# First-score pass: query tiles taken at a step of two columns instead of four, maxima stored in 8-byte pieces

## The chip, the cores and the metric

The kernel runs on one core of one Trainium2 chip. The metric is device time in microseconds of one execution, the median of several. TensorE here has two clock levels, 1.2 and 2.4 GHz; the profile gives the granted clock as a share of the full one.

## The reference

Multi-head self-attention over images of 16 batches, 512 channels and 32 x 32 positions, so that S = 1024 tokens, 8 heads, 64 channels a head:

```
xr   = x.reshape(B, C, S).transpose(0, 2, 1)
qkv  = (xr @ w_qkv + b_qkv).reshape(B, S, 8, 192)
q, k, v = split(qkv, 3)
attn = softmax(einsum('bihd,bjhd->bijh', q, k) * 64 ** -0.5, axis=2)   # over j, the keys
out  = einsum('bijh,bjhd->bihd', attn, v).reshape(B, S, 512)
out  = (out @ w_proj + b_proj).transpose(0, 2, 1).reshape(B, C, H, W) + x
```

## The kernel before

Everything on TensorE is computed in float32r, with operands split in a high and a low part where one product isn't exact enough. The work is cut into units: a batch is 8 heads x 8 units = 64 units, 1024 in all. `body(B)` is written out for each engine, and in unit U an engine does its part of several stages that run one behind the other:

- TensorE first makes the transposed scores of this unit: two tiles `st` of 128 keys x 512 queries, each from two matmuls (L471 and L473). The row maximum of each query is subtracted inside the second one: row 0 of `k2` is ones and row 0 of `q2` holds the negated maxima, one for each query column.
- The maxima come from a pass of their own, the first-score pass, six units ahead (`MAX0 = 6`). `first_scores` (L416 to L420) takes 128 queries as the stationary operand (a tile of `q1`) and runs the 1024 keys of `k1` past them in two matmuls of 512 columns, into `s1` (`s` in the trace). VectorE takes the maximum of each row of `s1` (L658) and puts it into one column of `nm`, [128 partitions, 8 tiles].
- Then one group out of the projections (q and k of a later head, L397; v, L413; the output, L397), into `ps_g`.
- Then the products with v of the unit before (L531, L533), into `ps_o`. Once in four units the sums of the exponentials go through two matmuls with ones (L518, L519).

ScalarE computes the exponentials (L592, L595), GpSimd the low part (L760), VectorE sums them (L652, L655), takes the maximum and moves projections out of PSUM.

The maxima have to go from a column per tile (one query a partition) to one row (one query a column). SyncE does this through memory, twice a head, for four tiles at a time, which are half the queries: `store_max(n)` (L254) writes four columns of `nm` into `max_d[n]`, 512 values, and `load_max(n)` (L258) reads these 2 KB as a row of `q2`. The row must come out in the order of the query columns, and a partition's four values must fall where they belong. Before, tile `it` takes the columns `it % 4`, `it % 4 + 4`, ... of its half, so that the four values of a partition belong to four neighbouring queries and are written as one 16-byte piece. In SyncE's order `store_max` stands in units 2 and 6 of a head, `load_max` in units 3 and 7, and TensorE waits for the row (`max_loaded`) ahead of L471 in units 0 and 4. Everything on SyncE is issued in program order, so a wait there holds what stands behind it.

Of the kernel before, what the change touches and what calls it, by code (L numbers as in the profile page):

```python
# [5 lines left out]
def attention_kernel(nc, x, w_qkv, b_qkv, w_proj, b_proj, out):  # L6
    f32, f32r = mybir.dt.float32, mybir.dt.float32r
# [4 lines left out]
    P = 128  # L12
# [6 lines left out]
    HALF = S // NH  # L19
# [45 lines left out]
    def cols(n):  # L65
        return slice(n * HALF, (n + 1) * HALF)
# [36 lines left out]
    with ctx:  # L103
        def sb(name, shape, dt=f32):
            return ctx.enter_context(nc.sbuf_tensor(name, shape, dt))
# [4 lines left out]
        def dram(name, shape):  # L110
            return nc.dram_tensor(name, shape, f32, kind="Internal").ap()
# [3 lines left out]
        max_d = dram("max_d", [NH, HALF])  # L115
# [11 lines left out]
        q1 = [sb(f"q1_{i}", [P, S], f32r) for i in range(2)]  # L127
# [4 lines left out]
        p = sb("p", [P, 4, HALF])  # L132
# [14 lines left out]
        nm = sb("nm", [P, IT], f32r)  # L147
# [15 lines left out]
        s1 = ctx.enter_context(nc.psum_tensor("s1", [P, S], f32))  # L163
# [77 lines left out]
        def _(sp):  # L241
# [9 lines left out]
                             ).then_inc(q2_filled[n], 16)  # L251

            def store_max(n):
                sp.dma_start(max_d[n].rearrange("(p t) -> p t", p=P), nm[:, 4 * n:4 * n + 4].bitcast(f32)  # L254
                             ).then_inc(max_stored[n], 16)

            def load_max(n):
# [53 lines left out]
            fill_q2(0, 0)  # L311
            sp.wait_ge(max_done, 4)
            store_max(0)
            sp.wait_ge(max_stored[0], 16)
            load_max(0)

            def body(B):
                b, at = B.b, B.at
                for U in range(UNITS):
# [9 lines left out]
                    if u == 2 and B.now:  # L329
                        sp.wait_ge(max_done, at(UNITS, 8 * h + 8))  # L330
                        store_max(1)
# [9 lines left out]
                    if u == 6 and B.on(h + 1, HEADS):  # L341
                        sp.wait_ge(max_done, at(UNITS, 8 * (h + 1) + 4))
                        store_max(0)
# [49 lines left out]
        def _(pe):  # L393
# [22 lines left out]

            def first_scores(head, it):
                for n in range(NH):
                    mm = nc.tensor.matmul(s1[:, cols(n)], q1[head % 2][:, it // 4 * HALF + it % 4:(it // 4 + 1) * HALF:4],  # L419
                                          k1[head % 2][:, cols(n)], start=True, stop=True)  # L420
                return mm

# [8 lines left out]
            for m in range(KT):  # L431
                for k in range(KT):
                    mm = nc.tensor.matmul(s1[:, m:m + 1], wp_stage[:, k, m * P:(m + 1) * P], bv[:, k:k + 1],
                                          start=k == 0, stop=k == KT - 1)
# [9 lines left out]
            for it in range(MAX0):  # L444
                if it:
                    pe.wait_ge(max_done, it)
                first_scores(0, it).then_inc(s1_done, 1)
# [4 lines left out]
            def body(B):  # L452
# [3 lines left out]
                for U in range(UNITS):  # L456
# [18 lines left out]
                    if B.on(event := U + MAX0, UNITS):  # L475
                        head, it = divmod(event, IT)
                        if it == 0:
                            pe.wait_ge(moved[head % 2], at(16 * MOVES * HEADS // 2, 16 * MOVES * (head // 2 + 1)))
                        pe.wait_ge(max_done, at(UNITS, event))
                        first_scores(head, it).then_inc(s1_done, 1)  # L480
# [322 lines left out]
```

## Time and profile before

| | |
|---|---|
| median of 3 runs | 4039.3 us (4038.45 to 4039.53) |
| profiled execution, its own time | 4035.91 us |
| its span, first to last instruction | 4034.1 us |
| granted TensorE clock, mean | 0.996 |
| busy, share of the span | PE 97%, weight loads 83%, VectorE 82%, GpSimd 75%, ScalarE 73% |
| DMA engines, q1 | 42.1% of 16 engines' time |

PE is TensorE's matmuls and PEld its weight loads, which run beside the matmuls. A matmul's record of some 390 ns is longer than the distance from one start to the next (some 230 ns), since successive matmuls overlap; the distance between starts is what costs time. SPq is SyncE's issue of DMAs.

### The profile page before, as it was taken

Reading aid. Unit: us, or ns where it says so; the run is one execution under the profiler, and the core shown is the slowest. Engines: PE = TensorE matmul, PEld = TensorE weight load, DVE = VectorE, ACT = ScalarE, POOL = GpSimd, SP = SyncE. Lnnn points to the kernel's source line nnn. Section 1 sums busy time; section 2 is a strip of 40 time slices with the busy share of each in tenths; the row PEclk is TensorE's granted clock in tenths of the full one; section 3 lists DMA queues with packets and bytes.
Section 4 is the critical chain, followed back from the end, with each engine's and each line's share of the span. In section 5 each row is a group of like instructions: output and inputs, shape, how many; then the busy total and the mean of one; then the engine's idle time right before and its main releaser. Section 6 shows DMA issues by size and latency. Waiting matters only on the chain.

```text
span 4034.1 us, 60038 instructions
## 1 busy us (share of the span) xinstructions
PE 3933.0 (97%) x18464; PEld 3355.3 (83%) x18464; DVE 3309.2 (82%) x4442; ACT 2934.7 (73%) x5527; POOL 3008.7 (75%) x2376
## 2 busy tenths in 40 slices
PE   4999999999999999999999999999999999999997
PEld 3878888888888888888888888888888888888885
DVE  3888888888888888888888888888888888888884
ACT  2777777777777777777777777777777777777774
POOL 1787777787777877777777777877778777777775
PEclk9999999999999999999999999999999999999999
DMA  6343443444334444443444434443344444434432
GB/s 185 86 121 106 120 110 106 112 117 127 102 102 114 111 125 115 117 105 100 130 108 118 112 105 112 118 129 100 101 116 111 125 114 113 108 99 130 109 86 71
DMA packets 263375, 453.33 MB, mean 112 GB/s; under 512 B 107920, under 2 KB 118160, under 8 KB 258960
## 3 DMA queue, kind: packets, MB, share of 16 engines
q1 hardware_dynamic: 263056, 449.48, 42.1%
q8 instruction: 150, 2.46, 0.3%
q14 instruction: 169, 1.38, 0.1%
HBM read 206.58 MB, written 41.42 MB: 61 GB/s over the span
## 4 chain that ended last, share of the span: by engine, by line
PE 88%; issue 4%; DVE 3%; ACT 3%; POOL 1%; SPq 1%; DMA 1%; ACTq 0%; POOLq 0%; DVEq 0%
PE ps_g L397 24%; PE s L419 10%; PE ps_o L533 10%; PE ps_o L531 10%; PE st L473 10%; PE st L471 10%; PE ps_g L413 9%; DVE acc L655 2%; PE st L518 1%; PE st L519 1%; ACT p_hl L595 1%; ACT x_h L550 1%; ACT p L592 1%; POOL p_hl L760 1%; DVE stage L734 0%
## 5 line engine op out<-in xcount | busy, mean ns | idle before, releaser
L760 POOL TENSOR_TENSOR p_hl<-p,p_hl 128x512 fp32r<-128x512 f32 x2048 | 2603.7, 1292 | 934.5 <-ACT p_hl L595 933.6
L592 ACT ACTIVATE p<-st 128x512 f32<-128x512 f32 x2048 | 1232.5, 602 | 711.5 <-PE st L473 700.1
L658 DVE TENSOR_REDUCE nm<-s 128x1 fp32r<-128x1024 f32 x1024 | 1250.6, 1221 | 370.2 <-PE s L419 359.3
L655 DVE TENSOR_TENSOR acc<-acc,p 128x512 f32<-128x512 f32 x1792 | 1236.3, 690 | 26.2 <-ACT p_hl L595 0.5
L595 ACT ACTIVATE p_hl<-st 128x512 fp32r<-128x512 f32 x2048 | 1240.8, 606 | 0.0
L531 PE MATMUL ps_o<-p_hl,v_hl 128*128 128x512 f32 x2048 | 801.5, 391 | 4.3 <-POOL p_hl L760 3.6
L473 PE MATMUL st<-q,k 128*128 128x512 f32 x2048 | 803.4, 392 | 0.0
L533 PE MATMUL ps_o<-p_hl,v_hl 128*128 128x512 f32 x2048 | 800.4, 391 | 0.0
L471 PE MATMUL st<-q,k 128*128 128x512 f32 x2048 | 798.3, 390 | 0.4 <-DMA q<-max_d 0.4
L397 PE MATMUL ps_g<-x_h,wq 128*128 128x512 f32 x2016 | 711.6, 393 | 6.6 <-DVE qk_l L636 6.6
L419 PE MATMUL s<-k,q 128*128 128x512 f32 x2048 | 646.4, 396 | 9.4 <-DVE nm L658 9.4
L419 PEld LDWEIGHTS s<-k,q 128*128 128x128 f32 x2048 | 554.9, 309 | 53.8 <-DVE nm L658 13.3
L531 PEld LDWEIGHTS ps_o<-p_hl,v_hl 128*128 128x128 f32 x2048 | 385.2, 188 | 89.0 <-POOL p_hl L760 12.2
L471 PEld LDWEIGHTS st<-q,k 128*128 128x128 f32 x2048 | 384.6, 188 | 83.3 <-issue 1.1
L473 PEld LDWEIGHTS st<-q,k 128*128 128x128 f32 x2048 | 384.8, 188 | 81.1
L397 PEld LDWEIGHTS ps_g<-x_h,wq 128*128 128x128 f32 x2016 | 378.3, 188 | 83.5 <-DVE qk_l L636 11.3
L533 PEld LDWEIGHTS ps_o<-p_hl,v_hl 128*128 128x128 f32 x2048 | 385.3, 188 | 74.4
L413 PE MATMUL ps_g<-wv,x_h 128*128 128x256 f32 x2016 | 404.7, 283 | 0.0
L397 PE MATMUL ps_g<-x_l,wq 128*128 128x512 f32 x1008 | 398.4, 395 | 0.0
L397 PE MATMUL ps_g<-os_hl,wp_h 128*128 128x512 f32 x1024 | 327.3, 401 | 24.9 <-POOL os_hl L776 13.6
L413 PEld LDWEIGHTS ps_g<-wv,x_h 128*128 128x128 f32 x2016 | 332.5, 192 | 0.1
L611 ACT CAST acc_h<-acc 128x512 fp32r<-128x512 f32 x256 | 150.5, 588 | 210.1 <-DVE acc L655 210.1
(78 smaller groups left out, 3699.5 us busy)
## 6 DMA issues: line engine op xcount, KB each, us to landing
wq<-wq_d SPq DMA_DIRECT2D x128, 512.0 KB, 4.5
k<-qk_h SPq DMA_DIRECT2D x256, 256.0 KB, 4.2
wv<-wv_d SPq DMA_DIRECT2D x32, 1024.0 KB, 5.5
q<-qk_h SPq DMA_DIRECT2D x128, 256.0 KB, 3.8
q<-qk_l SPq DMA_DIRECT2D x128, 256.0 KB, 4.9
k<-qk_l SPq DMA_DIRECT2D x128, 256.0 KB, 5.1
q<-q SPq DMA_DIRECT2D x256, 128.0 KB, 4.9
rinv<-rinv_d SPq DMA_DIRECT2D x256, 128.0 KB, 2.8
```

The lines of the kernel that those rows point to most:

```text
L397: mm = nc.tensor.matmul(bank[:], left(i, k), right(j, k), start=e == 0, stop=e == NT - 1)
L413: mm = nc.tensor.matmul(bank[:, tile * 4 * D:(tile + 1) * 4 * D], xs[j][:, k, at:at + P], wv[:, i, k, :], start=e == 0, stop=e == NT - 1)
L419: mm = nc.tensor.matmul(s1[:, cols(n)], q1[head % 2][:, it // 4 * HALF + it % 4:(it // 4 + 1) * HALF:4], k1[head % 2][:, cols(n)], start=T ...
L471: nc.tensor.matmul(st[slot % RING][:], k1[i][:, keys], q1[i][:, cols(n)], start=True, stop=False)
L473: nc.tensor.matmul(st[slot % RING][:], k2[i][:, keys], q2[:, cols(n)], start=False, stop=True).then_inc(st_done, 1)
L531: nc.tensor.matmul(ps_o[:], values, p_h[:, slot, :], start=pair == 0 and e == 0, stop=False)
L533: mm = nc.tensor.matmul(ps_o[:], values, p_l[:, slot, :], start=False, stop=pair == 3 and e == 1)
L592: nc.scalar.activation(p[:, to, :], st[slot % RING][:], ACT.Exp)
L595: nc.scalar.activation(p_h[:, to, :], st[slot % RING][:], ACT.Exp).then_inc(st_free, 1)
L655: nc.vector.tensor_tensor(acc[:], acc[:], probs, ALU.add).then_inc(acc_done, 1)
L658: nc.vector.tensor_reduce(nm[:, it:it + 1], s1[:], AXX, ALU.max, negate=True).then_inc(max_done, 1)
L760: nc.gpsimd.tensor_tensor(p_l[:, to, :], p[:, to, :], p_h[:, to, :].bitcast(f32), ALU.subtract).then_inc(pl_done, 1)
```

## The change

Tile `it` now takes the columns `it % 2`, `it % 2 + 2`, ... of a quarter of the queries (256 columns), instead of `it % 4`, `it % 4 + 4`, ... of a half (512). Four tiles still cover a half. The stationary operand of L419 (L420 after the change) is read at a step of 8 bytes instead of 16. A partition's four maxima now belong to two pairs of neighbouring queries, 256 queries apart, so the store writes two pieces of 8 bytes a partition, 256 pieces instead of 128. The number, order, sizes and waits of the instructions on all five engines stay the same; in the program's order only the form of the store changes, from 128x4 to 128x2x2.

```diff
             def store_max(n):
-                sp.dma_start(max_d[n].rearrange("(p t) -> p t", p=P), nm[:, 4 * n:4 * n + 4].bitcast(f32)
+                sp.dma_start(max_d[n].rearrange("(a p t) -> p a t", a=2, p=P),
+                             nm[:, 4 * n:4 * n + 4].bitcast(f32).rearrange("p (a t) -> p a t", a=2)
                              ).then_inc(max_stored[n], 16)
...
             def first_scores(head, it):
                 for n in range(NH):
-                    mm = nc.tensor.matmul(s1[:, cols(n)], q1[head % 2][:, it // 4 * HALF + it % 4:(it // 4 + 1) * HALF:4],
+                    mm = nc.tensor.matmul(s1[:, cols(n)], q1[head % 2][:, it // 2 * 2 * P + it % 2:(it // 2 + 1) * 2 * P:2],
                                           k1[head % 2][:, cols(n)], start=True, stop=True)
```

## Rows read from the trace of the kernel before

**Rows 1.** The page: span, busy time, and the granted clock in 40 slices.

```profile
span 4034.1 us, 60038 instructions
PE 3933.0 (97%) x18464; PEld 3355.3 (83%) x18464; DVE 3309.2 (82%) x4442; ACT 2934.7 (73%) x5527; POOL 3008.7 (75%) x2376
...
PEclk9999999999999999999999999999999999999999
```

**Rows 2.** Chain that ended last, by line, from 100 to 3950 us.

```profile
by line: PE ps_g L397 24.8%; PE ps_o L533 10.9%; PE ps_o L531 10.9%; PE st L473 10.8%; PE s L419 10.8%; PE st L471 10.7%; PE ps_g L413 9.3%; issue 3.6%; DVE acc L655 1.9%; PE st L518 1.4%; PE st L519 1.4%; ACT p_hl L595 0.9%; ACT x_h L550 0
```

**Rows 3.** Waits of PE, 100 to 3950 us: us in total, times, longest.

```profile
PE ps_g L397 <- DVE qk_l L636: 6.6, 15, 0.7
PE ps_g L397 <- DVE stage L734: 5.9, 14, 0.4
PE st L518 <- DVE acc_l L698: 4.1, 4, 1.2
```

**Rows 4.** Weight loads by form, whole span: busy us, mean ns; idle before.

```profile
L419 PEld LDWEIGHTS s<-k,q 128*128 128x128 f32 x2048 | 554.9, 309 | 53.8 <-DVE nm L658 13.3 <-issue 0.7
L471 PEld LDWEIGHTS st<-q,k 128*128 128x128 f32 x2048 | 384.6, 188 | 83.3 <-issue 1.1
L413 PEld LDWEIGHTS ps_g<-wv,x_h 128*128 128x128 f32 x2016 | 332.5, 192 | 0.1
```

**Rows 5.** Timeline of PE, units without a wait: start, us.

```profile
2009.65 0.39 PE L471 MATMUL st<-q,k 128*128 128x512 f32 x1
2009.88 0.39 PE L473 MATMUL st<-q,k 128*128 128x512 f32 x1
2010.11 0.39 PE L471 MATMUL st<-q,k 128*128 128x512 f32 x1
2010.34 0.40 PE L473 MATMUL st<-q,k 128*128 128x512 f32 x1
2010.57 0.63 PE L419 MATMUL s<-k,q 128*128 128x512 f32 x2
2011.03 0.28 PE L413 MATMUL ps_g<-wv,x_h 128*128 128x256 f32 x1
2011.15 0.28 PE L413 MATMUL ps_g<-wv,x_l 128*128 128x256 f32 x1
...
2012.47 0.40 PE L518 MATMUL st<-acc_h,ones 128*128 128x512 f32 x1
...
2013.86 0.39 PE L471 MATMUL st<-q,k 128*128 128x512 f32 x1
...
2014.54 0.40 PE L473 MATMUL st<-q,k 128*128 128x512 f32 x1
2014.77 0.63 PE L419 MATMUL s<-k,q 128*128 128x512 f32 x2
2015.23 0.39 PE L397 MATMUL ps_g<-x_h,wq 128*128 128x512 f32 x1
...
2017.52 0.39 PE L471 MATMUL st<-q,k 128*128 128x512 f32 x1
...
2021.19 0.39 PE L471 MATMUL st<-q,k 128*128 128x512 f32 x1
```

**Rows 6.** Windows, L419 alone: PE busy (union) and count.

```profile
1100.00:2100.00 1000.00, 163.65 (x522) 141.39 (x522) 1.00 0.43 112
```

**Rows 7.** Windows, tile ps_o alone: PE, PEld, DVE, ACT busy and counts.

```profile
1100.00:2100.00 1000.00, 280.64 (x1045) 193.24 (x1046) 44.78 (x65) 37.75 (x65) 1.00 0.43 112
```

**Rows 8.** Line L419, 1100 to 2100 us: duration ns, min/median/max.

```profile
L419 PEld LDWEIGHTS s<-k,q x522: 308/309/310, 1102.5 to 2098.0; 128*128 128x128 f32 x174
L419 PE MATMUL s<-k,q x522: 387/394/401, 1102.7 to 2098.3; 128*128 128x512 f32 x174
```

**Rows 9.** Weight loads, 74 to 90 us, while the granted clock is half.

```profile
L419 PEld LDWEIGHTS s<-k,q 128*128 128x128 f32 x12 | 3.4, 323 | 11.6 <-DVE nm L658 11.5
L473 PEld LDWEIGHTS st<-q,k 128*128 128x128 f32 x2 | 0.7, 334 | 0.1
L471 PEld LDWEIGHTS st<-q,k 128*128 128x128 f32 x2 | 0.6, 310 | 1.2 <-issue 1.1
```

**Rows 10.** Timeline of SyncE's DMA issues.

```profile
2013.01 0.35 SPq L254 DMA_DIRECT2D max_d<-nm  x1
2013.75 0.22 SPq L350 DMA_DIRECT2D sum_d<-rinv  x1
2014.01 0.47 SPq L364 DMA_DIRECT2D rinv<-rinv_d  x1
2014.52 0.43 SPq L258 DMA_DIRECT2D q<-max_d  x1
2015.00 0.34 SPq L261 DMA_DIRECT2D wq<-wq_d  x1
2015.39 0.47 SPq L355 DMA_DIRECT2D s<-sum_d  x1
2018.63 0.48 SPq L250 DMA_DIRECT2D q<-q  x1
```

**Rows 11.** DMA issues: KB each, median us from issue to landing.

```profile
max_d<-nm SPq DMA_DIRECT2D x256, 2.0 KB, 1.4
...
s<-sum_d SPq DMA_DIRECT2D x256, 2.0 KB, 3.1
...
bv<-b_qkv_in SPq DMA_DIRECT2D x2, 1.0 KB, 3.0
...
bp<-b_proj_in SPq DMA_DIRECT2D x1, 2.0 KB, 2.4
```

## Prediction, made before the changed kernel ran

> **What bounds the kernel now.** I read the page first. TensorE's matmuls are busy for 3933.0 of 4034.1 us, the next engine, VectorE, for 82% [rows 1], and the granted clock is full in the slices of the page [rows 1]. The chain that ended last says the same for the long middle: the PE lines named between 100 and 3950 us add up to 91% of it, and L419, the line that the change touches, is 10.8% [rows 2]. The waits of PE in that stretch are few and short: the three largest are 33 waits with 16.6 us together [rows 3]. So what counts is the distance between the starts of successive matmuls, and a nanosecond saved in it is mostly a nanosecond off the end.
>
> Then I looked at what L419 pays more than its neighbours. Its weight load, the only one that reads every fourth element, takes 309 ns on the record, against 188 ns for L471 and 192 ns for L413, which read contiguous columns [rows 4]; in the middle it is 308 to 310 in all 522 cases [rows 8]. That is 121 ns more, on 2048 loads, but it isn't 2048 x 121 = 248 us of time, since a load runs beside the matmul ahead of it. What leaks out has to be read from the starts.
>
> **What leaks out.** Ordinary 512-column matmuls start 0.23 us apart (2009.65 to 2010.34: three distances, 0.69 us to two decimals; a finer value below) [rows 5]. The four `ps_o` matmuls of a unit overlap in their records, so the union of the four is three distances and one duration: 280.64 us over 1045/4 = 261 units is 1.0742 us, less one duration of 0.392 leaves 0.682, or 227 ns a distance (0.392 is my reading of records of 0.39 and 0.40) [rows 5, 7]. For L419 a pair's union is one distance and one duration: 163.65/261 = 0.627 us, less 0.387 (the second of the pair has the shorter record, the minimum of the line) is 0.240 us [rows 6, 8]. So the second L419 starts 240 ns behind the first, 13 ns more than ordinary.
>
> The 240 has a meaning. Contiguous loads can't go faster than one in 120 ns: L413's matmuls have only 256 columns, half of 512, and start 0.12 us apart (2011.03, 2011.15), a little more than half of 227 [rows 5]. Take that as what a contiguous load occupies; with the additional 121 ns of the record [rows 4], the strided load occupies 120 + 121 = 241 ns, which is the distance measured. The load of L419 is thus longer than the matmul it hides behind by some 13 ns, and that is the whole visible cost. For the distances ahead of the pair and behind it the view has too few digits: from the last L473 to the first matmul behind the pair it is 2010.34 to 2011.03 and 2014.54 to 2015.23, 0.69 us for three distances, of which the middle one is 0.240, so the two at the ends are 0.225 each with an error of some 5 ns, no different from 227 [rows 5]. Three ordinary ones in the same units take 0.69 and 0.68 us (2009.65 to 2010.34, 2013.86 to 2014.54) [rows 5]. So I take 13 ns a pair; the bounds are 8 and 18, by the reading of the ends.
>
> **Part 1, the step of two.** The load now reads 8 bytes apart instead of 16. The trace has only two points: contiguous, 120 ns occupied, and 16 bytes, 241 ns. Below 120 and above 241 nothing speaks for it. What matters is on which side of 227 ns the new load falls, since only what is over 227 shows. If the cost goes by how many 16-byte lines are fetched (32, 128, and now 64 for 128 elements), a line through the two points gives 120 + 121 x 32/96 = 160 ns. If a fetch of a line costs 241/128 = 1.9 ns and is hidden when two elements come out of it, it gives 120. Both are well under 227, and both give the full 13 ns; only "any step costs the same" gives nothing. I take the full gain.
> The Trainium skill bears on this twice and not with one voice. "SBUF — State Buffer", section "Door 1: The DMA port swizzle", says that lines are 16 bytes and that two hits on a line are needed for full bandwidth; by that the new step reads at the full rate and the sum is the one below. The same passage says that four fp32 can be strided for free; by that the step of four would have cost nothing, the change would be worth 0, and the time would stay 4039. The trace disagrees with this second sentence: 309 against 188 ns [rows 4].
>
> The price: a batch's pairs are 64, 1024 in all. Six are in the prologue, where VectorE and TensorE alternate and the clock is half; there L419's loads take 323 ns, and contiguous ones 310 and 334, so I count nothing for them [rows 9]. 1018 x 13 ns = 13.2 us. Not all of it reaches the end. L419 is 10.8% of the chain between 100 and 3950 us, that is 416 us [rows 2], and its pairs at 0.463 us each (0.69 less one distance of 227) would be 1010 x 0.463 = 468 us if all lay on it [rows 5]: 89%. The rest of the chain goes through VectorE, ScalarE and GpSimd. So between 0.89 x 13.2 = 11.8 and 13.2 us arrive. I take 13.0, the upper end, since PE's own waits in that stretch are so few [rows 3].
>
> **Part 2, the store.** 256 pieces instead of 128, same 2 KB. The store takes 1.4 us from issue to landing [rows 11]. For 256 small pieces the nearest row is `bv` (256 pieces of 4 bytes, from memory, 3.0 us), and `bp` with 512 such pieces lands in 2.4 [rows 11]. So it is between 1.4 and 3.0 us; I take 1.6, near the low end, since the source and destination are those of the old store and `bp` shows that 256 pieces more don't bring a microsecond. What hides it: in one instance the store is issued at 2013.01, the load of the row at 2014.52, and the next, the fetch of `wq` and the sums' transfer, at 2015.00 and 2015.39; then SyncE has nothing until 2018.63 [rows 10]. The sums matmul L518 at 2012.47 marks unit 1 of four, L471 at 2013.86 and 2017.52 begin units 2 and 3, and the one at 2021.19 is that which needs the row [rows 5]. The load has no landing time on the page; a like one (2 KB from memory, `s<-sum_d`) has 3.1 us [rows 11]. 2014.52 + 3.1 = 2017.6, 3.6 us ahead of 2021.19. Even a store of 3.0 us leaves 2.0. Behind it on SyncE the next one, the sums for the reciprocal, is late by at most the same 1.6 us, with an idle stretch of 3.2 us behind it. Cost 0. Once, at the start of unit 0, nothing covers it, which is 0.2 us and at most 1.6. A longer issue on SyncE (0.35 us now [rows 10]) disappears in the same idle stretch.
>
> **The sum.** 4039.3 - 13.0 + 0.2 = 4026.5 us. The profiled execution ran in 4035.91 us (span 4034.1), 3.4 under the median of the three runs; the differences above are of one execution and are taken off the median.
>
> **The rivals.**
> *No gain from the new step.* The load costs 241 ns at any step but one element, so L419 stays at 240 ns and the time at 4039. The trace has no load at 8 bytes, so nothing excludes it; for it speaks that the price is a clean doubling, against it that a plain "not contiguous" should hardly cost by a fetch of a line.
> *Gain absorbed.* VectorE, busy 82%, is the second. If units are often held by its chain (L636 and L734 are what PE waits for [rows 3]), the 13 ns go into these waits. At the shares of the chain this is already counted; it would need half the units to be bound so for less than 8 us to arrive, time 4032 to 4036. 33 waits of 1018 units speak against it [rows 3].
> *Slower: the row of maxima comes too late.* If the store of 8-byte pieces takes more than 1.4 + 3.6 = 5.0 us, PE waits ahead of L471 in every fourth unit, 256 times. From 0.05 us beyond that (13/256) it eats the gain; a landing of 5.5 us would give 0.5 x 256 = 128 us, time 4154. The largest landing of small pieces shown is 3.0 us [rows 11], so I hold it for unlikely.
>
> **Numbers.** Full gain as forecast: 0.78, with times of 4021 to 4031 (pairs at 8 to 18 ns). Partly absorbed: 0.05. No gain: 0.14. Late maxima: 0.03. A measurement of this kernel can tell about 0.2%, 8 us, from no change; the forecast is 0.32%, and of its range the part above 4031 counts as no change. The range goes a little into the absorbed case: 4020 to 4034. Faster 0.78, same 0.19, slower 0.03.
>
> **What the profile after would show.** Right: the weight load of `s<-k,q` falls from 309 to under 240 ns, to 188 if two elements a line are enough; its PE windows fall from 163.65 to some 160 us for 522; the distance behind the pair becomes 0.68. The store's landing is under 2 us, and PE has no new wait for `max_d`. VectorE's waits for L419 stay as they are. Wrong: the load stays at 309, or the load falls and the span doesn't move, in which case waits of PE for VectorE have grown by as much.

## The result, and the profile after

The changed kernel takes 4030.81 us in the median (4028.94 to 4033.04, 14 runs), against 4038.82 us before (4036.01 to 4042.84, 14 runs): ratio 0.998, with an interval of 0.9972 to 0.9987, or 8.0 us less. The forecast was 12.8 us less.

The page of the changed kernel, which answers to [rows 1]; lines of the kernel are one higher than before from L255 on (L420 is the old L419):

```profile
span 4028.1 us, 60038 instructions
PE 3919.4 (97%) x18464; PEld 3264.3 (81%) x18464; DVE 3308.2 (82%) x4442; ACT 2932.4 (73%) x5527; POOL 3005.6 (75%) x2376
...
DMA packets 296143, 453.33 MB, mean 113 GB/s; under 512 B 140688, under 2 KB 150928, under 8 KB 291728
```

The span is 6.0 us shorter, PE is busy 13.6 us less, and there are 32768 more packets, as 128 more in each of 256 stores.

Groups of PE and PEld by form: busy us, mean ns, idle before.

```profile
L472 PE MATMUL st<-q,k 128*128 128x512 f32 x2048 | 799.5, 390 | 6.3 <-issue 4.4 <-DMA q<-max_d 1.9
L398 PE MATMUL ps_g<-x_l,wq 128*128 128x512 f32 x1008 | 392.5, 389 | 0.0
L420 PEld LDWEIGHTS s<-k,q 128*128 128x128 f32 x2048 | 396.6, 194 | 88.9 <-DVE nm L659 13.0
```

The load fell from 309 to 194 ns [rows 4], almost to the 188 of a contiguous one. But PE now stands idle for 6.3 us ahead of the matmuls that need the row of maxima. The DMA issues say why (KB each, median us to landing):

```profile
max_d<-nm SPq DMA_DIRECT2D x256, 2.0 KB, 3.2
```

The store lands in 3.2 us instead of 1.4 [rows 11]. In a unit of the middle, the order of issues is that of [rows 10], and the load of the row, issued 1.5 us behind the store before, now comes 3.1 us behind it:

```profile
2010.72 0.39 SPq L254 DMA_DIRECT2D max_d<-nm  x1
2011.43 0.22 SPq L351 DMA_DIRECT2D sum_d<-rinv  x1
2011.70 0.47 SPq L365 DMA_DIRECT2D rinv<-rinv_d  x1
2013.86 0.21 SPq L259 DMA_DIRECT2D q<-max_d  x1
```

There it costs nothing, as the prediction said. Near the end, where units are shorter, it does. Timelines of PE and of SyncE in the last batch:

```profile
3961.84 0.40 PE L534 MATMUL ps_o<-p_hl,v_hl 128*128 128x512 f32 x1
3963.32 0.47 PE L472 MATMUL st<-q,k 128*128 128x512 f32 x1 [1.08 <-issue]
```

```profile
3957.69 0.39 SPq L254 DMA_DIRECT2D max_d<-nm  x1
...
3960.83 0.21 SPq L259 DMA_DIRECT2D q<-max_d  x1
```

The load is issued at 3960.83 and the matmul starts 2.5 us later, 1.48 us behind the start of the matmul before it. The view gives "issue" as the end of that wait, and it has no landing time for this load; that the wait is for the row is read from the order of the two timelines, and from the kernel with the step alone, which doesn't have it (experiment 1). The view has seven such waits, 4.4 us together, and 1.9 us at the start of unit 0, where it was 0.4.

**Where the gain arises.** The prediction looked for it between the two matmuls of the pair and didn't find the right place. Windows of L420 alone, to be held against [rows 6]:

```profile
1100.00:2100.00 1000.00, 165.22 (x526) 101.53 (x525) 1.00 0.44 114
```

165.22/263 = 0.628 us a pair, where it was 163.65/261 = 0.627 [rows 6]: no change. But this union is one distance and the record of the second matmul, and the two moved against each other: over the pairs of that window the distance fell from 240 to 233 ns and the record grew from 387 to 395. PE's timeline shows the rest:

```profile
2012.22 0.39 PE L474 MATMUL st<-q,k 128*128 128x512 f32 x1
2012.45 0.63 PE L420 MATMUL s<-k,q 128*128 128x512 f32 x2
2012.92 0.39 PE L398 MATMUL ps_g<-x_h,wq 128*128 128x512 f32 x1
2013.15 0.39 PE L398 MATMUL ps_g<-x_l,wq 128*128 128x512 f32 x1
2013.37 0.62 PE L398 MATMUL ps_g<-x_h,wq 128*128 128x512 f32 x2
2013.83 0.39 PE L398 MATMUL ps_g<-x_l,wq 128*128 128x512 f32 x1
2014.05 0.39 PE L398 MATMUL ps_g<-x_h,wq 128*128 128x512 f32 x1
2014.28 0.39 PE L532 MATMUL ps_o<-p_hl,v_hl 128*128 128x512 f32 x1
...
2016.10 0.63 PE L420 MATMUL s<-k,q 128*128 128x512 f32 x2
```

The three distances from the last L474 to the first matmul behind the pair are 0.70 us here and 0.69 in the next unit, as they were (0.69) [rows 5]; the forecast was 0.68. The six matmuls behind it take 2012.92 to 2014.28, 1.36 us. The same six in the kernel before:

```profile
2015.23 0.39 PE L397 MATMUL ps_g<-x_h,wq 128*128 128x512 f32 x1
2015.46 0.40 PE L397 MATMUL ps_g<-x_l,wq 128*128 128x512 f32 x1
2015.70 0.62 PE L397 MATMUL ps_g<-x_h,wq 128*128 128x512 f32 x2
2016.16 0.39 PE L397 MATMUL ps_g<-x_l,wq 128*128 128x512 f32 x1
2016.39 0.39 PE L397 MATMUL ps_g<-x_h,wq 128*128 128x512 f32 x1
2016.62 0.39 PE L531 MATMUL ps_o<-p_hl,v_hl 128*128 128x512 f32 x1
```

They took 1.39 us. So the long load disturbed matmuls that come after it and whose own loads are ordinary. A count over all starts of the trace gives, as medians by place in a unit with q, k or output matmuls, in ns from one start to the next (the places left out are 227 in both kernels):

| | last `st` to `s` | `s` to `s` | `s` to `ps_g` | the five inside `ps_g` | `ps_g` to `ps_o` | unit |
|---|---|---|---|---|---|---|
| before | 231 | 240 | 224 | 231, 236, 228, 233, 231 | 227 | 3667 |
| changed | 230 | 233 | 233 | 231, 227, 227, 227, 227 | 227 | 3647 |

A unit with v matmuls falls from 3746 to 3733 ns. The trace has 744 units of the first kind and 249 of the second: 744 x 20 + 249 x 13 ns = 18.1 us. The distances 233, 236, 228, 233, 231 also stand behind the group of v matmuls with 256 columns, in both kernels and in the one with contiguous tiles of experiment 2. So the pattern doesn't belong to a strided load alone; what makes it no run shows.

### The profile page after: what moved, and what is told of

Read it like the earlier page. It is cut to its first block, busy times and chain, and to the rows that moved or that the text cites. A ratio compares the mean times of both kernels' runs of the same rounds, so it can differ in the third digit from the quotient of the medians.

```text
span 4028.1 us, 60038 instructions
## 1 busy us (share of the span) xinstructions
PE 3919.4 (97%) x18464; PEld 3264.3 (81%) x18464; DVE 3308.2 (82%) x4442; ACT 2932.4 (73%) x5527; POOL 3005.6 (75%) x2376
## 4 chain that ended last, share of the span: by engine, by line
PE 89%; issue 3%; DVE 3%; ACT 2%; SPq 1%; DMA 1%; POOL 1%; ACTq 0%; POOLq 0%; DVEq 0%
PE ps_g L398 24%; PE s L420 11%; PE ps_o L532 11%; PE ps_o L534 11%; PE st L474 11%; PE st L472 10%; PE ps_g L414 9%; DVE acc L656 1%; PE st L519 1%; PE st L520 1%; ACT p_hl L596 1%; ACT x_h L551 1%; ACT p L593 0%; POOL p_hl L761 0%; DVE stage L735 0%
## 5 line engine op out<-in xcount | busy, mean ns | idle before, releaser
L474 PE MATMUL st<-q,k 128*128 128x512 f32 x2048 | 800.7, 391 | 0.0
L420 PE MATMUL s<-k,q 128*128 128x512 f32 x2048 | 646.9, 396 | 9.0 <-DVE nm L659 9.0
L420 PEld LDWEIGHTS s<-k,q 128*128 128x128 f32 x2048 | 396.6, 194 | 88.9 <-DVE nm L659 13.0
L474 PEld LDWEIGHTS st<-q,k 128*128 128x128 f32 x2048 | 385.1, 188 | 80.8
L398 PE MATMUL ps_g<-os_hl,wp_h 128*128 128x512 f32 x1024 | 323.8, 398 | 25.2 <-POOL os_hl L777 13.6
```

The costliest lines, as they stand in the source:

```text
L398: mm = nc.tensor.matmul(bank[:], left(i, k), right(j, k), start=e == 0, stop=e == NT - 1)
L474: nc.tensor.matmul(st[slot % RING][:], k2[i][:, keys], q2[:, cols(n)], start=False, stop=True).then_inc(st_done, 1)
```

## Experiments

**1. The two halves apart.** One kernel has the step of two with the old 16-byte store, one the step of four with the new store. In both the maxima reach other queries of the same half. "Theory A" below is the reading given above: the step gives some 18 us, and the late row takes a part back.

```diff
# e1: only this
-  q1[head % 2][:, it // 4 * HALF + it % 4:(it // 4 + 1) * HALF:4]
+  q1[head % 2][:, it // 2 * 2 * P + it % 2:(it // 2 + 1) * 2 * P:2]
# e2: only this
-  sp.dma_start(max_d[n].rearrange("(p t) -> p t", p=P), nm[:, 4 * n:4 * n + 4]...)
+  sp.dma_start(max_d[n].rearrange("(a p t) -> p a t", a=2, p=P), nm[:, 4 * n:4 * n + 4]....rearrange("p (a t) -> p a t", a=2))
```

> Step of two in the first-score pass, the store of the maxima left as before (128 pieces of 16 bytes); so the maxima of a half reach other queries of the same half. Theory A (two effects of opposite sign): the weight load falls to 194 ns, the medians of the distances in a unit fall by 20 ns (q, k and output units) and 13 ns (v units), together 18 us, and no new wait for the row of maxima appears: time about 4021 us, ratio 0.9955. Rival B (the store costs nothing, all that the step gives is what the whole change gave): time 4031 us, ratio 0.998.

> Step of four kept, the store in 256 pieces of 8 bytes; so the maxima of a half reach other queries of the same half. Theory A: landing of the store 3.2 us instead of 1.4, PE waits at the start of some groups of four units, in the first and the last batch above all, 6 to 9 us in all: time 4045 to 4048 us, ratio 1.0015 to 1.0025. Rival B: 4039 us, ratio 1.000.

Measured, on one chip, before 4038.32 us: the step alone 4025.03 us (0.9969, interval 0.9956 to 0.9981), 13.3 us less; the store alone 4045.26 us (1.0018, interval 1.0009 to 1.0027), 6.9 us more. Their sum, -6.4 us, agrees with the -8.0 of the change within the intervals. The store came out as expected (4045 to 4048); the step fell short of the 4021 us expected. With the step alone the store lands in 1.4 us again, PE has hardly a wait for the row, and the shorter projection matmuls are there:

```profile
L471 PE MATMUL st<-q,k 128*128 128x512 f32 x2048 | 798.6, 390 | 0.2 <-DMA q<-max_d 0.2
...
L397 PE MATMUL ps_g<-x_l,wq 128*128 128x512 f32 x1008 | 392.4, 389 | 0.0
```

So theory A holds in its two effects of opposite sign. Of the 18.1 us of the medians 13.3 arrive (bounds by the interval 8 to 18); the medians by place are the same as in the changed kernel.

The same traces, counted by batch, say where the rest is. From the first `st` matmul of a batch to that of the next, the 14 middle batches take 245.03 us in the mean before and 244.05 with the step alone: 0.98 us less each, 13.7 together. The medians would give 48 x 20 + 16 x 13 ns = 1.17 us a batch, 16.4 together. In those batches the output units give 12.7 ns each and not 20, and those in unit 6 of a head nothing. The last batch gives 0.9 us. The start and the first batch can't be read from one execution: in the kernel of experiment 3 that stores each piece twice, where TensorE does the same work as before, the first unit starts 1.0 us later and the first batch takes 1.4 us longer than in the profiled execution of the kernel before. With the store alone the middle batches are as before (245.03 us), the last one takes 229.24 us instead of 226.69, and the wait at unit 0 grows from 0.4 to 1.6 us. That is 3.8 of the 6.9 us; the rest lies in the start and the first batch, or is a difference between executions.

**2. Load against step.** Contiguous tiles and a step of three, both with the old store; with three the tiles overlap, so that some queries are taken twice and others not at all. In both, maxima reach other queries.

```diff
# e4
+  q1[head % 2][:, it * P:(it + 1) * P]
# e5
+  q1[head % 2][:, it // 4 * HALF + it % 4:it // 4 * HALF + it % 4 + 3 * P:3]
```

> Contiguous query tiles (step of one), store as before; so the maxima reach other queries of the same half. Theory A: the load is 188 ns, the distances of the pair and behind it 227 instead of 233 ns: some 6 to 12 ns a unit less than with a step of two, 4009 to 4016 us. Rival (two elements out of a 16-byte line are already full rate, and the 233 ns are something else than the load): 4021 us as with a step of two.

> Step of three (12 bytes), store as before; the tiles overlap, so some queries are counted twice and the maxima reach other queries. Loads so far: step 1 188 ns, step 2 194, step 4 309. If the cost is a fetch of a 16-byte line that two elements hide, a step of three has pairs of elements in one line only in every second case (three lines for four elements): a load between, 230 to 280 ns. If it goes by the step alone, below or at 8 bytes free, above it full price: 309 ns.

Contiguous: 4009.38 us (0.9931, interval 0.9918 to 0.9943), 28.9 us less, which is 15.7 us less than with a step of two, as expected by theory A and not by its rival. The distances in a q, k or output unit are all 227 ns (unit 3627), as theory A had it. Step three: one execution, 4033.31 us. The loads, contiguous first, then step three:

```profile
L419 PEld LDWEIGHTS s<-k,q 128*128 128x128 f32 x2048 | 384.8, 188 | 93.7 <-DVE nm L658 14.1 <-issue 0.3
```

```profile
L419 PEld LDWEIGHTS s<-k,q x2048: 250/252/334, 76.6 to 3958.1; 128*128 128x128 f32 x187
```

The records are 188, 194, 252 and 309 ns for 32, 64, 96 and 128 lines of 16 bytes: 58 and 57 ns for each 32 lines above 64, that is 1.8 ns a line, and 6 ns for the first 32 more. So "below 8 bytes free, above it full price" falls, and a price by the line fits. In these four kernels the lines grow exactly as the step does, so a price by the step itself, above 8 bytes, would give the same numbers; no run separates the two.

The record of the load is not the price of the load, however:

| step | load, ns | a middle batch, us | time, us |
|---|---|---|---|
| one | 188 | 243.17 | 4009.38 |
| two | 194 | 244.05 | 4025.03 |
| three | 252 | 244.50 | 4033.31 (one execution) |
| four | 309 | 245.03 | 4038.32 |

From one to two the load grows by 6 ns and a batch by 0.88 us; from two to four it grows by 115 ns and a batch by 0.98 us. Even at a step of two, where the load is shorter than one matmul distance (194 against 227 ns) and only 6 ns longer than a contiguous one, the pair and the distance behind it stay at 233 ns, and a q, k or output unit takes 20 ns more than with contiguous tiles (3647 against 3627). Why so small a difference in the load costs as much as a large one no run shows.

**3. What makes the store slow: the number of pieces, their size, or their place.** First each half's store cut into two DMAs of 128 pieces of 8 bytes, the first one issued two units earlier.

```diff
-            def store_max(n):
+            def store_max(n, a):
+                sp.dma_start(max_d[n, 2 * P * a:2 * P * (a + 1)].rearrange("(p t) -> p t", p=P),
+                             nm[:, 4 * n + 2 * a:4 * n + 2 * a + 2].bitcast(f32)).then_inc(max_stored[n], 16)
```

> The changed kernel, with each half's maxima stored in two DMAs of 128 pieces of 8 bytes, the first issued two units earlier (units 0 and 4). If the number of pieces in a DMA sets the landing: each lands in 1.4 to 1.6 us, the row of maxima is there in time, and the time is 4021 to 4023 us, ratio 0.9957. If the size of a piece (8 bytes) sets it: each lands in about 3.2 us and the time stays at 4031 us.

Both expectations missed the time: 4063.88 us (1.0065, interval 1.0052 to 1.0077). The second store of each half, 256 in all, lands in 3.0 us in the median, against 3.2 with twice the pieces: half the pieces hardly land sooner. The first stores, one of which stands behind the moves of the next head, land in 4.2 and 5.6 us:

```profile
max_d<-nm SPq DMA_DIRECT2D x512, 1.0 KB, 3.8
```

```profile
PE st L477 <- issue: 34.1, 29, 2.3
```

The waits of PE for the row are 34.1 us in 29 places. The 3.0 us for 128 pieces of 8 bytes, against 1.4 for 128 of 16, rule out the number of pieces in a DMA as the cause.

Then twice the number of 16-byte pieces (the second copy is never read), and the 8-byte pieces 64 bytes apart, which the load of the row collects again. One execution each.

```diff
# e10
+                twice = nm[:, 4 * n:4 * n + 4].bitcast(f32).unsqueeze(1).broadcast_to([P, 2, 4])
+                sp.dma_start(max_d[n].rearrange("a (p t) -> p a t", p=P), twice
# e11
-        max_d = dram("max_d", [NH, HALF])
+        max_d = dram("max_d", [NH, 2, P, 16])
-                sp.dma_start(max_d[n].rearrange("(a p t) -> p a t", a=2, p=P),
+                sp.dma_start(max_d[n, :, :, 0:2].rearrange("a p t -> p a t"),
```

> The kernel before (step of four), each store writes its 16-byte pieces twice, to two places 2 KB apart: 256 pieces of 16 bytes in one DMA; the second copy is never read. If the number of pieces sets the landing it is about 3.2 us, as with 256 pieces of 8 bytes. If the size of a piece sets it: 1.4 to 1.6 us.

> The changed kernel with its 256 pieces of 8 bytes written to places 64 bytes apart, so that no two pieces are neighbours in memory; the load of the row collects them as 256 pieces of 8 bytes. If several small pieces written into one 64-byte stretch hold each other up: landing 1.4 to 1.8 us. If a piece of 8 bytes alone is slow, wherever it goes: 3 us or more.

The rows of the stores, 256 pieces of 16 bytes first, then 256 of 8 bytes at 64 bytes:

```profile
max_d<-nm SPq DMA_DIRECT2D x256, 4.0 KB, 2.1
```

```profile
max_d<-nm SPq DMA_DIRECT2D x256, 2.0 KB, 1.6
```

256 pieces of 16 bytes take 2.1 us, above the 1.4 to 1.6 expected and far from 3.2. The same 256 pieces of 8 bytes that took 3.2 us side by side take 1.6 us at 64 bytes, as expected for pieces that hold each other up. So neither their number nor their size alone makes the store slow, but small writes close together in memory. The number is worth no more than the 0.2 us from 1.4 to 1.6. The 2.1 us of the first kernel weren't expected; since the second has as many pieces, they too point at the place, for its 16-byte pieces lie side by side. At 64 bytes the pieces share no 64-byte stretch, but they are also spread over 16 KB instead of 2; which of the two counts no run shows. Times: 4038.28 us, as before, and 4028.57 us.

**4. Versions that give every maximum to its query.** Contiguous tiles with 4-byte pieces in the store; contiguous tiles and step two with the 16-byte store, where the load of the row does the reordering by reading 4-byte or 8-byte pieces; and both of these with the load issued one unit earlier, ahead of the transfers of x, the residual and the output.

```diff
# e7: contiguous tiles, and
+                sp.dma_start(max_d[n].rearrange("(t p) -> p t", p=P), nm[:, 4 * n:4 * n + 4]...
# e8: contiguous tiles, old store, and
+                sp.dma_start(q2[0:1, cols(n)].bitcast(f32).rearrange("o (t p) -> o t p", t=4),
+                             max_d[n:n + 1, :].rearrange("o (p t) -> o t p", t=4), ...
# e9: step two, old store, and
+                sp.dma_start(q2[0:1, cols(n)].bitcast(f32).rearrange("o (a p t) -> o a p t", a=2, t=2),
+                             max_d[n:n + 1, :].rearrange("o (p a t) -> o a p t", a=2, t=2))
# e12 = e8, e13 = e9, and for both halves, here for n = 1
-                    if u == 3 and B.now:
-                        sp.wait_ge(max_stored[1], ...); load_max(1)
+                    if u == 2 and B.now:            # behind the load of rinv
+                        sp.wait_ge(max_stored[1], ...); load_max(1)
```

> Contiguous query tiles and the store in 512 pieces of 4 bytes, so that every maximum reaches its query. Two effects: the step of one gives 29 us (measured with the 16-byte store), the store of 4-byte pieces lands later than the 3.2 us of 8-byte pieces. If landing grows with the number of pieces from 1.4 (128) and 3.2 us (256) it is some 5 to 7 us and the row is often late: 4025 to 4060 us. If any piece under 16 bytes lands in about 3.2 us: waits as in the changed kernel, 7 us, time 4016 to 4018 us.

> Contiguous query tiles, the store as before in 128 pieces of 16 bytes, and the load of the row reads 512 elements of 4 bytes at a step of 16 bytes, so that every maximum reaches its query. If only small writes are slow to land: store 1.4 us, the load is longer by the 512 packets of 9 ns on the DMA engines it gets (0.3 us on 16, 1.2 us on 4), few waits: 4010 to 4016 us. If small pieces are slow on either side (the load lands some 2 us later or more): 4016 to 4025 us.

> Query tiles at a step of two, the store as before in 128 pieces of 16 bytes, and the load of the row reads 256 pieces of 8 bytes in the right order. If only small writes are slow to land: as the kernel with the step alone, 4025 to 4027 us. If small reads are as slow: 4031 us as the changed kernel.

> Contiguous tiles, 16-byte store, load with 4-byte reads (as the third kernel of the group before), and the load of the row issued one unit earlier, behind the load of the reciprocals and ahead of the transfers of x, of the residual and of the output. If SyncE's waits for the output transfers are what made the row late in 22 places (21 us): these waits go, 4012 to 4018 us. If the 512 reads themselves are too slow: 4030 us or more.

> Step of two, 16-byte store, load with 8-byte reads, and the load issued one unit earlier in the same way. Nearly all waits for the row are gone: 4023 to 4025 us, against 4027 without the move. If the earlier wait on SyncE delays the sums or the x transfers: 4027 us or more.

| | us | ratio, interval |
|---|---|---|
| e7, 4-byte stores | 5490.37 | 1.3592 (1.3574 to 1.3611) |
| e8, contiguous, 4-byte reads | 4036.39 | 0.9996 (0.9987 to 1.0005) |
| e12, the same, load earlier | 4024.54 | 0.9965 (0.9952 to 0.9979) |
| e9, step two, 8-byte reads | 4026.86 | 0.9972 (0.9961 to 0.9983) |
| e13, the same, load earlier | 4027.91 | 0.9971 (0.9960 to 0.9983) |

The kernel with 4-byte stores is the rival "the row comes too late" in full size. Its load is issued ten microseconds behind the store, PE waits for the row in every group of four units, and the granted clock is 0.904 in the mean, where it was 0.996. In one instance PE waits 4.45 us ahead of 2029.98; from 2030.80 to 2034.20 the granted clock is then 0.52, near the lower of its two levels, and matmuls start up to 0.43 us apart, where 0.23 is ordinary. In the page's row of slices, where a 9 is anything from 90%, it shows as five eights; before there was none:

```profile
2017.52 0.38 SPq L254 DMA_DIRECT2D max_d<-nm  x1
...
2027.49 0.24 SPq L258 DMA_DIRECT2D q<-max_d  x1
```

```profile
PE st L471 <- issue: 1010.7, 255, 7.2
```

```profile
PEclk8889999999899999999999999999999999999998
```

No expectation came near it (4016 to 4060): of the 1451 us more 1010.7 are idle time, and most of the rest lies in slow matmuls, PE's busy time having grown by 446 us (3933.0 to 4379.4).

Small reads are cheaper than small writes. 256 reads of 8 bytes leave nearly all of the step's gain, as expected (4026.86 against 4025.03 without reordering, a difference inside the intervals). 512 reads of 4 bytes make the row late in 22 places and give 4036.39 us, above the 4010 to 4025 expected and 27 above contiguous tiles without reordering; 512 writes of 4 bytes give 1481 us more than those tiles. The load one unit earlier takes half of that away (waits of PE, without and with it):

```profile
PE st L473 <- issue: 21.3, 22, 1.9
```

```profile
PE st L473 <- issue: 9.5, 10, 2.1
```

It gains 12 us there, less than the 4012 to 4018 us expected if SyncE's waits for output transfers were the whole cause, so that cause is shown only for a part; with 8-byte reads it gains nothing, where 4023 to 4025 us were expected. 4024.54 us is the lowest of the versions that keep each maximum at its query, 14.2 us under the kernel before. Neither the next, 4026.86, nor the change itself is clearly different from it, since their intervals overlap.

## Why the prediction came out as it did

**The bound: right. The way to the end: too good.** PE bounds the kernel, and what shortens it arrives, though less fully than put: 13.3 of 18.1 us, where 89 to 100% were expected. "33 waits of 1018 units" counts only waits above the view's limit and those between 100 and 3950 us. In the middle batches 84% arrive (13.7 of 16.4 us), and the output units are where the gain is lost.

**Part 1, the load: its record right, its price wrong.** The record fell as forecast, to 194 ns, and the steps of one to four fit a price of 1.8 ns a line above 64 lines. Of the passage in "SBUF — State Buffer", section "Door 1: The DMA port swizzle", of the Trainium skill, the sentence on two hits on a line comes close for the record (194 against 188 ns) and not for the time (4025.03 against 4009.38 us); the one that four fp32 can be strided for free is not borne out (309 ns). What failed is the step "only what is over 227 shows": by the working's own measure the new load occupies 120 + 6 = 126 ns, far under 227, and should have cost nothing. The pair's distance stayed at 233 ns, and contiguous tiles gave another 15.7 us. The rule for hiding a load fell with it, and nothing measured replaces it yet.

**Part 1, the size: right in the sum by luck.** The forecast was 13.0 us for the step and 13.3 were measured. But 13.0 was to be all that the strided load costs, and all of it is 28.9 us (experiment 2), of which the step of two gives back less than half. The step of the working that failed said that the leak is 13 ns in one distance, "and that is the whole visible cost". Against contiguous tiles a q, k or output unit of the kernel before is 40 ns longer (3667 against 3627). With the step of two the distance of the pair fell by only 7 ns, the next one rose by 9, and four distances inside the group behind the pair lost 20, which is what the whole unit gained. The reading of the ends, three distances of 0.69 us, was right and showed nothing; the six matmuls behind weren't looked at, though their 1.39 us instead of 6 x 0.227 = 1.36 stood in the trace.

**Part 2, the store: wrong, and most of what kept the change at 8 us.** Forecast +0.2 us, measured +6.9 (store alone). Two readings failed. The landing was put at 1.6 us, with a bound of 3.0 from the rows of other small DMAs; it is 3.2 in the median and up to 5.4. The bias loads that served for the bound read small pieces from memory; this store writes them side by side, which is the slow case. And the slack of 3.6 us was taken from one instance in the middle. It is smaller in the last batch, which takes 228.95 us in the changed kernel and 225.77 with the step alone, 3.2 us more. The start of unit 0 waits 1.9 us instead of the 0.2 of the step alone, and the 14 middle batches lose 0.08 us each, 1.1 together. The prediction had the rival, "the row of maxima comes too late", with the threshold of 5.0 us for all 256 places. It came in a small form, at few places, below that threshold.

**The other rivals.** "No gain from the new step" is excluded by the load of 194 ns and by the step alone. "Gain absorbed" had 4032 to 4036 us. A part of the gain was absorbed, 2.7 us in the middle batches, so there is something in it, but it isn't what set the result.

**The numbers.** 4030.8 us lies in the range of 4020 to 4034 and the sign was right. The gain is 0.20%, with an interval of 0.13 to 0.28%, which excludes zero, where 0.32% was forecast. The step alone would have come within half a microsecond of its forecast, by the luck told above, and the store took back 6.9 us.

## What to carry to other kernels

A weight load that isn't contiguous costs not only where it stands, and not by the length of its record: compare the whole unit's length, start to same start, and the matmuls behind it, ahead of the single distance. The loss has to be measured against a contiguous load, as here with the kernel that leaves the maxima at other queries and shows that 28.9 us are to be had. When a layout is changed for one engine, price the DMA that must now put the data in order on its own row, and look for its slack at the tightest places (first and last batch, behind waits of the queue), not at a typical one. If something has to be in small pieces, write it in the large ones and read it in the small ones: 8-byte writes cost 6.9 us here, 8-byte reads some 2 us, which is inside the noise.

## What the runs showed of the hardware that was not expected

- Writes of small pieces that lie side by side land late though their packets are short (9 ns in the median, of 8 bytes as of 16): 128 pieces of 16 bytes 1.4 us, 128 of 8 bytes 3.0 us, 256 of 8 bytes 3.2 us. For 512 of 4 bytes the view has no landing time; the load that waits for them is issued 8.1 to 11.3 us behind the store. The same 256 pieces of 8 bytes 64 bytes apart take 1.6 us. Why neighbours hold each other up no run shows.
- A float32r weight load of 128 columns takes 188, 194, 252 and 309 ns at a step of 4, 8, 12 and 16 bytes. The kernel's time doesn't follow: the first 6 ns of these cost 15.7 us, the next 115 ns 13.3.
- A load of 309 ns between ordinary ones leaves a pattern of 231, 236, 228, 233 and 231 ns in the distances behind it, in a q, k or output unit. With 188 ns they are all 227; with 194 ns the two around the second load are 233.
